# Who negates the row maximum: a four-column multiply moved from Vector to Scalar in a sliding-window attention block

## The chip, the cores and the metric

The kernel runs on the 8 cores of one Trainium2 chip. Every core computes 512 tokens of the output on its own; nothing is exchanged between cores. The time is that of the slowest core, in device microseconds (us). The engines of a core go by these names: TensorE is PE (its weight loads PEld), VectorE is DVE, ScalarE is ACT, GpSimd is POOL, SyncE is SP.

## The reference, cut to what matters

```python
c   = ((x * ys) @ w_cond) * d                    # ys = cond / sqrt(512), d = rsqrt(...)
q, k, v = c @ w_qkv                              # 16 heads of 32
scores = einsum(q, k) / sqrt(32)                 # each block of 128 queries sees 256 keys
scores = where(band_mask, scores, -1e30)         # exactly 128 keys are allowed per query
attn   = softmax(scores)                         # the part that the change touches
x   = x + (attn @ v) @ w_out
h_t = tanh(x_t @ Wx + b + h_(t-1) @ Wh)          # a recurrence over 2048 tokens
x   = x + relu(h @ W1 + b1) @ W2 + b2
```

All is float32. The softmax is exp(SCALE * s - SCALE * max(s)), divided by its row sum, with SCALE = 1/sqrt(32). So the exp needs, for every query and head, the number -SCALE * max(s) as its bias.

## The kernel before, in words

A core goes through three stages: the attention (to about 146 us), the recurrence in 37 rounds over many short runs at once (to about 287 us), and the feed-forward part. Each float32 product is made of three matmuls of rounded parts: a tensor has a `_hi` part, which ACT writes as a rounded copy, and a `_lo` part, the rest, which DVE makes by a subtraction.

The attention is a software pipeline written out by hand. Its work is cut into 17 units, one for four heads of a block of 128 queries; `UNIT_LIST` gives their order: four units of block 1, one unit for the 32 warm-up queries of block 0 (unit 4), then blocks 2, 3 and 4. The list `MAIN` (`rows` in the code) has a row of projections for each slot: slot 0 `v2`, slot 1 `v0`, slot 2 `v3`, slot 3 `xTB0 xTB1`, slot 4 `cTB0`, slot 5 `cTB1`, and so on. All engines walk the slots in this order, each in its own instruction queue:

- PE in slot s: `turn_probs(s-4)` (transposes, L1403), `probs_v(s-5)` (L1422), `scores(s)` (L1393), then the projections of the row. `scores(U)` first waits on `exp_done` for the exp of unit U-2, since there are two banks for scores.
- DVE in slot s: `mask(s-4)` (own_T and prev_T, L1011 and L1012), `max_of(s)`, the `_lo` parts of xT and x1T, `invert(s-1)` (L992, the reciprocal of the row sums), then the other `_lo` parts (cT L923, k and q L912, oT L906).
- ACT in slot s: the `_hi` parts of oT, xT, x1T and the xp copies (L716), then the four exps of unit s (L768), then the `_hi` parts of cT, q and k and the copy of v (L702).
- POOL: one large subtraction `w_x_lo` (L604), the two `q_apart` products (L612), then for each unit probs times row_inv (L621), as soon as `invert` is done.

`max_of(U)` takes scores in PSUM, 128x512: for block 1 it adds a bias (L979), then selects between own and previous keys by a mask (`copy_predicated`, L985), takes the maximum of each head (L986, to 128x4 in SBUF), and multiplies it by -SCALE (L987, 128x4 from SBUF to SBUF). The helper `own` makes DVE wait for each of its own results where the next instruction reads it.

Of the kernel before, what the change touches and what calls it, by code (L numbers as in the profile page):

```python
# [23 lines left out]
ALU = mybir.AluOpType  # L24
ACT = mybir.ActivationFunctionType
AX_X = mybir.AxisListType.X
# [43 lines left out]
def block_kernel(nc, xseq, cond, firsts, signs, w_cond, w_qkv, w_out, w_x, w_h, b_h, w1, b1, w2, b2, out):  # L70
# [25 lines left out]
    SCALE = float(HEAD) ** -0.5  # L96
# [155 lines left out]
    with ExitStack() as ctx:  # L252
        def sem(name):
            return ctx.enter_context(nc.semaphore(name))
# [33 lines left out]
        dve_step = sem("dve_step")  # L288
        select_gate = sem("select_gate")
        max_ready = sem("max_ready")  # L290
        exp_done = sem("exp_done")
        inv_ready = sem("inv_ready")
        norm_done = sem("norm_done")
# [93 lines left out]
        def block_of(U):  # L387

            return UNIT_LIST[U][0]
# [28 lines left out]
        def scores_of(U):  # L418

            all_s = score_bank[U % 2].rearrange("p b (h k) -> p (b h) k", h=2)  # L420
            first, second = all_s[:, :, 0:P], all_s[:, :, P:2 * P]
            return (all_s, second, first) if block_of(U) == 3 else (all_s, first, second)
# [230 lines left out]
        def _(act):  # L653
# [101 lines left out]
            for s, row in enumerate(rows):  # L755
                for item in row:
                    if item.kind == "oT" or item.kind in SOON:
                        emit(item)
                if s < UNITS:
                    U = s  # L760

                    act.wait_ge(max_ready, U + 1)
                    act.wait_ge(turn_done, CREDIT + U + 1 - 4)
                    if U == 0:

                        act.wait_ge(w_lo, BY_VECTOR)
                    for r in range(GH):
                        last = nc.scalar.activation(  # L768
                            probs[U % 4][:, r, :], scores_of(U)[1][:, r, :], ACT.Exp,
                            bias=neg_max[:, U % 4, r:r + 1], scale=SCALE, accum_out=row_sum[:, U % 4, r:r + 1])  # L770
                    last.then_inc(exp_done, 1)
                if s == W_H_SLOT:
                    act.wait_ge(w_h_in, 16)
                    nc.scalar.activation(w_h_hi[:, :, :], w_h_raw[:, :, :], ACT.Copy).then_inc(w_h_hi_set, 1)
                for item in row:
                    if item.kind != "oT" and item.kind not in SOON:
                        emit(item)
# [93 lines left out]
        def _(dve):  # L871
# [20 lines left out]
            def lo_part(item):  # L892
# [17 lines left out]
                if name in ("x1T", "q", "k"):  # L910
                    (rest, src), (rounded, _) = place_of(item, 1), place_of(item, 0)
                    last = nc.vector.tensor_tensor(rest, src, rounded.bitcast(F32), ALU.subtract)  # L912
                elif item.wide:
                    dst, factor = (xT, ys) if name == "xT" else (cT, demod)
                    src, to = (bank[:, PAD:], slice(0, WIDE)) if name == "xT" else (bank[:, 0:WIDE], slice(PAD, PAD + WIDE))
                    last = nc.vector.scalar_tensor_tensor(
                        out=dst[1][:, w, to], in0=src, scalar=factor[:, w:w + 1],
                        in1=dst[0][:, w, to].bitcast(F32), op0=ALU.mult, op1=ALU.subtract)
                else:
                    dst, factor = (xT, ys) if name == "xT" else (cT, demod)  # L920
                    for j in range(2):
                        c = 2 * w + j
                        last = nc.vector.scalar_tensor_tensor(  # L923
                            out=dst[1][:, c, 0:TT], in0=bank[:, j * TT:(j + 1) * TT], scalar=factor[:, c:c + 1],
                            in1=dst[0][:, c, 0:TT].bitcast(F32), op0=ALU.mult, op1=ALU.subtract)
# [41 lines left out]
            def own(ins):  # L967

                own_steps[0] += 1
                ins.then_inc(dve_step, 1)  # L970
                dve.wait_ge(dve_step, own_steps[0])

            def max_of(U):

                dve.wait_ge(scores_done, U + 1)
                _, prev, own_s = scores_of(U)
                if block_of(U) == 1:

                    own(nc.vector.tensor_scalar(prev, prev, before_seg[:, SEGS - 1:SEGS], None, ALU.add))  # L979
                if block_of(U) == 0:  # L980

                    dve.wait_ge(setup_gps, SET_HALO)
                dve.sem_inc(select_gate, 1)
                allowed = halo_pred if block_of(U) == 0 else own_pred
                own(nc.vector.copy_predicated(prev, allowed[:, :].unsqueeze(1).to_broadcast([P, GH, P]), own_s))  # L985
                own(nc.vector.reduce_max(row_max[:, U % 4, :], prev, AX_X))  # L986
                nc.vector.tensor_scalar(neg_max[:, U % 4, :], row_max[:, U % 4, :], -SCALE, None, ALU.mult)\  # L987
                    .then_inc(max_ready, 1)

            def invert(U):  # L990
                dve.wait_ge(exp_done, CREDIT + U + 1)
# [23 lines left out]
            for s, row in enumerate(rows):  # L1015
                if 0 <= s - LAG_T < UNITS:
                    mask(s - LAG_T)
                if s < UNITS:
                    max_of(s)
                for item in row:  # L1020
                    if item.kind in TURNS:
                        lo_part(item)
                if 0 <= s - 1 < UNITS:
                    invert(s - 1)
                for item in row:
                    if item.kind not in TURNS:
                        lo_part(item)
# [584 lines left out]
def build_program(nc, shapes):  # L1612
    args = [nc.dram_tensor(name, shape, F32, kind="ExternalInput").ap() for name, shape in shapes.items()]
    own = shapes["xseq"][0] // (CORES // 2)
    out = nc.dram_tensor("y", (own, shapes["xseq"][1]), F32, kind="ExternalOutput").ap()
    block_kernel(nc, *args, out)
# [38 lines left out]
```

## Time and profile before

| | |
|---|---|
| median of 3 runs | 380.88 us (379.95 to 381.04) |
| the profiled execution | 380.67 us |
| its slowest core (core 6), first to last instruction | 378.9 us |
| busy: PE, PEld | 94%, 85% of the span |
| busy: DVE, ACT, POOL | 63%, 47%, 12% |
| exps, L768: time | 24.0 us in 68 instructions |

The 1.8 us between 380.67 and 378.9 lie before the first and after the last instruction. Busy shares are means over stages with different limits, so what a change in the attention is worth is to be read from the rows of that stage. Rows of the timeline have a start, a duration, the engine, the line, the operation and its tiles with shapes; a bracket at the end is the idle time of that engine before it and what ended it. A line of the chain of waits is start, duration, engine, tile, line.

### The profile page before, as it was taken

Reading aid. Unit: us, or ns where it says so; the run is one execution under the profiler, and the core shown is the slowest. Engines: PE = TensorE matmul, PEld = TensorE weight load, DVE = VectorE, ACT = ScalarE, POOL = GpSimd, SP = SyncE. Lnnn points to the kernel's source line nnn. Section 1 sums busy time; section 2 is a strip of 40 time slices with the busy share of each in tenths; the row PEclk is TensorE's granted clock in tenths of the full one; section 3 lists DMA queues with packets and bytes.
Section 4 is the critical chain, followed back from the end, with each engine's and each line's share of the span. In section 5 each row is a group of like instructions: output and inputs, shape, how many; then the busy total and the mean of one; then the engine's idle time right before and its main releaser. Section 6 shows DMA issues by size and latency. Waiting matters only on the chain.

```text
span 378.9 us, 7124 instructions; the slowest of 8 cores (376.8 to 378.9 us)
## 1 busy us (share of the span) xinstructions
PE 357.1 (94%) x2710; PEld 320.7 (85%) x2710; DVE 240.5 (63%) x750; ACT 179.0 (47%) x608; POOL 45.5 (12%) x56
## 2 busy tenths in 40 slices
PE   1999989999999998999999999999999999999992
PEld 0699868788878778999999999999998888888871
DVE  0675697558778632788888888888788732233222
ACT  1646546342454634655656556565665233223210
POOL 2800082121232420000000000000001400000000
PEclk9999999999999998999999999999999999999999
DMA  6975000000008800670000000000000000000003
GB/s 181 322 166 146 2 2 0 2 2 2 2 1 267 291 2 0 189 257 2 2 0 3 2 1 3 2 0 3 0 3 30 0 0 2 0 0 3 0 1 118
DMA packets 11385, 18.97 MB, mean 50 GB/s; under 512 B 3952, under 2 KB 3952, under 8 KB 10832
## 3 DMA queue, kind: packets, MB, share of 16 engines
q1 hardware_dynamic: 10464, 17.66, 15.0%
q10 hardware_dynamic: 800, 0.53, 0.5%
q8 instruction: 23, 0.38, 0.4%
q0 software_dynamic: 80, 0.26, 0.2%
q14 instruction: 18, 0.15, 0.1%
HBM read 17.40 MB, written 1.05 MB: 49 GB/s over the span
## 4 chain that ended last, share of the span: by engine, by line
PE 83%; DVE 6%; ACT 4%; issue 3%; DMA 2%; ACTq 0%; DVEq 0%
PE ps L1461 24%; PE ps L1256 12%; PE ps L1258 11%; PE ps L1257 11%; PE ps L1466 8%; PE ps L1393 3%; ACT probs L768 2%; DMA x_nat<-xseq 2%; PE ps L1422 2%; PE ps L1449 2%; PE ps L1335 1%; PE ps L1357 1%; PE ps L1331 1%; DVE row_max L986 1%; PE ps L1403 1%
## 5 line engine op out<-in xcount | busy, mean ns | idle before, releaser
L1461 PE MATMUL ps<-states,w_h_hi 128*128 128x228 f32 (+2 forms) x576 | 129.9, 326 | 0.1
L1466 PE MATMUL ps<-states,w_h_lo 128*128 128x114 f32 (+2 forms) x541 | 119.9, 222 | 0.0
L1461 PEld LDWEIGHTS ps<-states,w_h_hi 128*128 128x128 f32 x576 | 107.4, 191 | 0.2 <-DVE states L1061 0.2
L1466 PEld LDWEIGHTS ps<-states,w_h_lo 128*128 128x128 f32 x541 | 104.0, 192 | 0.0
L789 ACT ACTIVATE states<-pre 128x114 fp32r<-128x114 f32 (+2 forms) x144 | 43.0, 299 | 52.8 <-DVE pre L1054 46.9
L1061 DVE TENSOR_TENSOR states<-pre,states 128x114 fp32r<-128x114 f32 (+2 forms) x148 | 40.3, 273 | 14.8 <-ACT pre L792 10.4
L1048 DVE TENSOR_TENSOR pre<-ps,xp 128x114 f32<-128x114 f32 (+2 forms) x144 | 36.2, 271 | 11.0 <-PE ps L1466 10.8
L810 ACT ACTIVATE hid_tmp<-ps,b_T 128x206 f32<-128x206 f32 x32 | 16.8, 634 | 54.1 <-PE ps L1258 54.1
L792 ACT ACTIVATE pre<-pre 128x114 f32<-128x114 f32 (+2 forms) x144 | 40.5, 282 | 0.0
L768 ACT ACTIVATE probs<-ps,neg_max 128x128 f32<-128x128 f32 x68 | 24.0, 367 | 34.7 <-DVE neg_max L987 29.9
L1054 DVE TENSOR_TENSOR pre<-pre,ps 128x114 f32<-128x114 f32 (+2 forms) x144 | 38.4, 267 | 1.2
L1156 DVE CAST hid_hi<-hid_tmp 128x512 fp32r<-128x512 f32 x16 | 8.0, 501 | 47.0 <-ACT hid_tmp L813 47.0
L1256 PE MATMUL ps<-states,w_hi_sb 128*128 128x512 f32 (+2 forms) x68 | 25.9, 382 | 0.0
L1257 PE MATMUL ps<-states,w_hi_sb 128*128 128x512 f32 (+2 forms) x68 | 25.9, 381 | 0.0
L1258 PE MATMUL ps<-states,w_lo_sb 128*128 128x512 f32 (+2 forms) x68 | 25.9, 380 | 0.0
L1256 PE MATMUL ps<-w_hi_sb,hid_hi 128*128 128x512 f32 x64 | 25.1, 392 | 0.0
L1258 PE MATMUL ps<-w_hi_sb,hid_lo 128*128 128x512 f32 x64 | 24.9, 390 | 0.0
L1257 PE MATMUL ps<-w_lo_sb,hid_hi 128*128 128x512 f32 x64 | 24.9, 389 | 0.0
L621 POOL TENSOR_TENSOR probs<-probs,row_inv 128x512 f32<-128x512 f32 x17 | 17.7, 1041 | 55.8 <-DVE row_inv L992 55.8
L632 POOL DMA_DIRECT2D b_rows<-b x1 | 0.7, 701 | 154.5 <-DVE off L1149 154.5
L1256 PE MATMUL ps<-cT_hi,w_qkv_hi 128*128 128x256 f32 (+2 forms) x56 | 17.2, 307 | 0.0
L1257 PE MATMUL ps<-cT_lo,w_qkv_hi 128*128 128x256 f32 (+2 forms) x56 | 16.9, 301 | 0.0
(208 smaller groups left out, 712.6 us busy)
## 6 DMA issues: line engine op xcount, KB each, us to landing
w_raw<-w SPq DMA_DIRECT2D x8, 1024.0 KB, 13.3
stage_probs<-w_cond SPq DMA_DIRECT2D x4, 256.0 KB, 8.3
stage_own<-w_qkv SPq DMA_DIRECT2D x1, 1024.0 KB, 10.8
stage_q<-w_qkv SPq DMA_DIRECT2D x1, 1024.0 KB, 13.2
stage_v<-w_qkv SPq DMA_DIRECT2D x1, 1024.0 KB, 15.5
stage_probs<-w_out SPq DMA_DIRECT2D x8, 128.0 KB, 3.7
stage_own<-w_x SPq DMA_DIRECT2D x1, 1024.0 KB, 8.7
w_h_raw<-w_h SPq DMA_DIRECT2D x1, 1024.0 KB, 8.0
```

Of the source, the lines that this page charges most:

```text
L621: nc.gpsimd.tensor_tensor(probs[U % 4][:, :, :], probs[U % 4][:, :, :], row_inv[:, U % 4, :].unsqueeze(2).to_broadcast([P, GH, P]), ALU.mu ...
L768: last = nc.scalar.activation(probs[U % 4][:, r, :], scores_of(U)[1][:, r, :], ACT.Exp, bias=neg_max[:, U % 4, r:r + 1], scale=SCALE, accu ...
L789: rounded = nc.scalar.activation(state(s + 1, m, 0, cols), pre[:, m, cols], ACT.Tanh)
L792: nc.scalar.activation(pre[:, m, cols], pre[:, m, cols], ACT.Tanh).then_inc(t_done, 1)
L1048: nc.vector.tensor_tensor(pre[:, m, columns(s)], step_bank[s % 2][m][:, 0, columns(s)], xp_of(s, columns(s))[:, m, :], ALU.add).then_inc(h ...
L1054: nc.vector.tensor_tensor(pre[:, m, columns(s)], pre[:, m, columns(s)], step_bank[s % 2][m][:, 1, columns(s)], ALU.add).then_inc(pre_ready, 1)
L1061: nc.vector.tensor_tensor(now[:, 1, :], pre[:, m, cols], now[:, 0, :].bitcast(F32), ALU.subtract)\
L1256: nc.tensor.matmul(dst, a[0], b[0], start=first, stop=False, tile_position=at)
L1257: nc.tensor.matmul(dst, a[0], b[1], start=False, stop=False, tile_position=at)
L1258: return nc.tensor.matmul(dst, a[1], b[0], start=False, stop=last, tile_position=at)
L1461: nc.tensor.matmul(sums[m][:, :, cols], w_h_hi[:, k, m * P:(m + 1) * P], state(s, k, slice(0, 2), cols), start=(taken[m] == 0 and not lo_w ...
L1466: last = nc.tensor.matmul(sums[m][:, 0, cols], w_h_lo_sb[:, k, m * P:(m + 1) * P], state(s, k, 0, cols), start=False, stop=(taken[m] == DC))
```

## The change

ACT gets the multiplication: an `activation` with the function Copy and scale -SCALE, from `row_max` to `neg_max`, 128x4, ahead of the four exps of each unit. Since the exps read `neg_max` as their bias, ACT waits for its own result through a new semaphore, `max_turned`. On DVE the multiplication falls away, and with it the wait for the reduce (`own` around it), since the reduce itself now signals `max_ready`.

```diff
@@ scalar engine, for each unit U
                         act.wait_ge(w_lo, BY_VECTOR)
+                    nc.scalar.activation(neg_max[:, U % 4, :], row_max[:, U % 4, :], ACT.Copy, scale=-SCALE)\
+                        .then_inc(max_turned, 1)
+                    act.wait_ge(max_turned, U + 1)
                     for r in range(GH):
@@ vector engine, max_of(U)
-                own(nc.vector.reduce_max(row_max[:, U % 4, :], prev, AX_X))
-                nc.vector.tensor_scalar(neg_max[:, U % 4, :], row_max[:, U % 4, :], -SCALE, None, ALU.mult)\
-                    .then_inc(max_ready, 1)
+                nc.vector.reduce_max(row_max[:, U % 4, :], prev, AX_X).then_inc(max_ready, 1)
```

How the queues read at two places. On ACT, around the exps of units 0 and 1 (slots 0 and 1), before:

```order
L667 ACTIVATE w_x_hi<-stage_own 128x2048 [waits w_in5]
L768 ACTIVATE probs_75,row_sum<-ps,neg_max 128x128 [waits turn_done,w_lo,max_ready,flags_set]
L768 ACTIVATE probs_75,row_sum<-ps,neg_max 128x128 x3
L702 ACTIVATE v_nat<-ps 128x512 [waits work_full]
L768 ACTIVATE probs_76,row_sum<-ps,neg_max 128x128 [waits turn_done,max_ready]
```

and with the change:

```order
L668 ACTIVATE w_x_hi<-stage_own 128x2048 [waits w_in5]
L768 ACTIVATE neg_max<-row_max 128x4 [waits turn_done,w_lo,max_ready,flags_set]
L772 ACTIVATE probs_75,row_sum<-ps,neg_max 128x128 [waits max_turned]
L772 ACTIVATE probs_75,row_sum<-ps,neg_max 128x128 x3
L703 ACTIVATE v_nat<-ps 128x512 [waits work_full]
L768 ACTIVATE neg_max<-row_max 128x4 [waits turn_done,max_ready]
L772 ACTIVATE probs_76,row_sum<-ps,neg_max 128x128 [waits max_turned]
```

The waits that stood on the first exp now stand on the small copy; the first exp has a wait on ACT's own copy. On DVE, the end of unit 2 and unit 3 (slots 2 and 3), before:

```order
L992 RECIPROCAL row_inv<-row_sum 128x4 [waits exp_done]
L979 TENSOR_SCALAR ps<-ps,before 128x4x128 [waits scores_done]
L985 COPY_PREDICATED ps<-own_pred,ps 128x4x128 [waits dve_step]
L986 TENSOR_REDUCE row_max<-ps 128x4 [waits dve_step]
L987 TENSOR_SCALAR neg_max<-row_max 128x4 [waits dve_step]
L923 SCALAR_TENSOR_TENSOR xT_lo<-ps,ys,xT_hi 128x256 [waits split_hi]
```

and with the change:

```order
L994 RECIPROCAL row_inv<-row_sum 128x4 [waits exp_done]
L983 TENSOR_SCALAR ps<-ps,before 128x4x128 [waits scores_done]
L989 COPY_PREDICATED ps<-own_pred,ps 128x4x128 [waits dve_step]
L990 TENSOR_REDUCE row_max<-ps 128x4 [waits dve_step]
L927 SCALAR_TENSOR_TENSOR xT_lo<-ps,ys,xT_hi 128x256 [waits split_hi]
```

The multiplication is gone, and so is the wait on the reduce's own result; `xT_lo` follows the reduce directly. Nothing else moves on any engine.

## Rows read from the trace of the kernel before

**Rows 1.** Chain of waits, slots 3 to 8: start us, us, piece.
```profile
60.29 0.70 DVE row_max L986
61.09 1.65 DVE xT_lo L923 x4
...
70.55 0.70 DVE row_max L986
71.74 1.24 ACT probs L768 x7
...
74.62 0.60 DVE own_T L1011
75.22 0.60 DVE prev_T L1012
...
76.45 0.70 DVE row_max L986
...
87.41 0.70 DVE row_max L986
```

**Rows 2.** Timeline of PE, the starts of scores(2) and scores(3).
```profile
52.28 0.39 PE L1258 MATMUL ps<-w_qkv_hi,cT_lo 128*128 128x512 f32 x1
53.76 0.39 PE L1393 MATMUL ps<-kT_hi,qT_hi 32*128 32x256 f32 x2 [1.09 <-ACT probs L768]
...
57.32 0.39 PE L1258 MATMUL ps<-w_qkv_hi,cT_lo 128*128 128x512 f32 x1
57.64 0.39 PE L1393 MATMUL ps<-kT_hi,qT_hi 32*128 32x256 f32 x2
```

**Rows 3.** Timeline of DVE, the end of unit 0 and the start of unit 2.
```profile
47.99 0.69 DVE L986 TENSOR_REDUCE row_max<-ps 128x4 f32<-128x512 f32 x1
48.72 3.40 DVE L987 TENSOR_SCALAR neg_max<-row_max 128x4 f32<-128x4 f32 x1
...
54.78 0.76 DVE L979 TENSOR_SCALAR ps<-ps,before 128x512 f32<-128x512 f32 x1
```

**Rows 4.** Line L987 on core 7, all units: ns min/median/max.
```profile
L987 DVE TENSOR_SCALAR neg_max<-row_max x17: 170/170/3395, 46.7 to 122.8; 128x4 f32<-128x4 f32 x17
```

**Rows 5.** Timeline of POOL at the same time.
```profile
47.49 4.60 POOL L604 TENSOR_TENSOR w_x_lo<-stage_own,w_x_hi 128x2048 fp32r<-128x2048 f32 x1 [28.92 <-ACT w_x_hi L667]
...
54.71 1.04 POOL L621 TENSOR_TENSOR probs<-probs,row_inv 128x512 f32<-128x512 f32 x1 [0.18 <-DVE row_inv L992]
```

**Rows 6.** Timeline of ACT, the first exp of unit 0.
```profile
52.20 0.37 ACT L768 ACTIVATE probs<-ps,neg_max 128x128 f32<-128x128 f32 x1 [4.80 <-issue]
```

**Rows 7.** Timeline of DVE and ACT, unit 5, behind the reduce at 70.55.
```profile
71.27 0.17 DVE L987 TENSOR_SCALAR neg_max<-row_max 128x4 f32<-128x4 f32 x1
71.35 0.17 DVE L992 RECIPROCAL row_inv<-row_sum 128x4 f32<-128x4 f32 x1
71.48 0.37 ACT L768 ACTIVATE probs<-ps,neg_max 128x128 f32<-128x128 f32 x1 [3.67 <-DVE neg_max L987]
```

**Rows 8.** Line L742 on ACT, a small operation of 128x4: ns min/median/max.
```profile
L742 ACT ACTIVATE demod<-demod_sq x1: 205/205/205, 19.3 to 19.3; 128x4 f32<-128x4 f32 x1
```

**Rows 9.** Timeline, slots 8 and 9: DVE after unit 8, an ACT copy.
```profile
88.30 0.66 DVE L906 TENSOR_TENSOR oT_lo<-ps,oT_hi 128x512 fp32r<-128x512 f32 x1
...
91.37 0.28 ACT L682 ACTIVATE oT_hi<-ps 128x128 fp32r<-128x128 f32 x1 [1.04 <-PE ps L1422]
```

**Rows 10.** Timeline, slots 16 and 17: the first exp of unit 16, then PE.
```profile
125.13 0.38 ACT L768 ACTIVATE probs<-ps,neg_max 128x128 f32<-128x128 f32 x1
...
128.01 0.42 PE L1422 MATMUL ps<-prev_T,v_nat 128*32 128x128 f32 x8 [0.80 <-DVE oT_lo L906]
```

**Rows 11.** Span of two cores and their mean granted clock.
```profile
core 0: 378.3 us, clock 0.993
...
core 6: 378.9 us, clock 0.993
```

**Rows 12.** Busy time of core 6 in a stretch; its granted clock is third from the end.
```profile
146.00:148.00 2.00, 2.00 (x12) 2.00 (x11) 0.75 (x9) 1.36 (x5) 0.00 (x0) 0.50 0.00 0
```

More of the change, by code:

```diff
@@ L290, in block_kernel @@
         max_ready = sem("max_ready")
+        max_turned = sem("max_turned")
         exp_done = sem("exp_done")
```

## The prediction

> **What bounds the kernel now.** I read the page's busy shares first: PE 94% of the span, so a change to a 0.17 us multiplication can matter only where PE waits, or where the chain that PE follows runs over DVE and ACT. Then I read the chain of waits in order of time. From slot 3 to slot 8 it is not on PE: it goes round DVE and ACT. A reduce on DVE (70.55) leads to the exps on ACT, those to the rounded copy on ACT, that to the `_lo` part on DVE, then both masks, the next selection and the next reduce (76.45) [rows 1]. One round is 5.90 us, and every piece of it counts. After slot 8 the chain lies on PE up to unit 16. Third, the timeline of PE, for its idle brackets. The largest is 1.09 us, before scores(2), and it waits for the exp of unit 0 [rows 2]. Fourth, why that exp is late: it starts at 52.20 [rows 6], 0.08 us after the end of the multiplication of unit 0, which started at 48.72 and took 3.40 us [rows 3]. The same instruction takes 0.170 us as a median; core 7 shows the same single long one (3.395) [rows 4], so this is no accident of one core. What is special about unit 0 is POOL: its `w_x_lo` runs from 47.49 to 52.09 [rows 5], and the multiplication ends 0.03 us after it.
>
> The reader is to see that the multiplication was held by POOL's operation, and that the reduce just before it (47.99, 0.69 us, its usual length) was not, though POOL was already running [rows 3, 5]. Likewise L979, which takes its data from PSUM, ran its 0.76 us from 54.78 inside a POOL operation that ran from 54.71 to 55.75 [rows 3, 5]. So what POOL holds up here is a Vector operation from SBUF to SBUF, not those on PSUM.
> The Trainium skill, "SBUF — State Buffer", section "Who interferes with whom", states this as a lock: a port pair shared by VectorE and GpSimd, taken by a tensor_scalar from SBUF to SBUF, not by a reduce, and never waited for by ScalarE. The trace agrees with the first two (3.40 us against 0.69 us); the third no row here shows.
>
> **The change part by part.**
>
> *Term 1, unit 0.* DVE no longer has the held instruction. Its reduce ends at 48.68; ACT is idle then (its bracket is 4.80 us long [rows 6]), multiplies in about 0.2 us and starts the exps at about 49.0 instead of 52.20. Scores(2) started 1.56 us after the first exp (53.76 - 52.20 [rows 2, 6]), so it could start at 50.5. PE is then still in its v0 matmuls, whose last starts at 52.28. Between the last of such matmuls and the scores PE needs 0.32 us where it doesn't wait (57.32 to 57.64), here it took 1.48 (52.28 to 53.76) [rows 2]. Gain 1.48 - 0.32 = **1.16 us**; the other two of the three microseconds are slack. Does the gain live on? Behind scores(2) come the maximum of unit 2, its exps, the copy of v3, the transposes of xTB1 and scores(3); each is released by the one before, and L979 of unit 2 starts at 54.78, right behind scores(2) [rows 3]. DVE has time for unit 1 before: L979, selection and reduce are some 2.3 us of work, and scores(1) come a whole slot of PE ahead of scores(2). So all shifts by 1.16.
>
> *Terms 2 and 3, DVE without its own wait.* At unit 3 the chain stays on DVE: reduce at 60.29, `xT_lo` at 61.09, 0.80 us apart, with wait and multiplication between [rows 1]. Where DVE goes from one 128x512 operation to the next without a wait they start 0.60 us apart (74.62, 75.22 [rows 1]). Gain 0.80 - 0.60 = **0.20**. At unit 8 the chain goes from the reduce (87.41 [rows 1]) over the reciprocal to `oT_lo` (88.30 [rows 9]), 0.89 us; left are 0.60 + 0.08 for the reciprocal (71.27 to 71.35 [rows 7]) = 0.68. Gain **0.21**. Bound from the other side: if the next operation can't start before the reduce is over, only the 0.08 of the multiplication goes, and each gain is 0.08.
> The Trainium skill, "VectorE: DVE Perf Modes", section "The DRAIN you can't avoid", speaks for that bound: the next operation waits until the pipe is empty, and a semaphore in between costs nothing extra. By it the sum below would be 0.25 us smaller; the 0.60 us above, shorter than the operation itself, speak against it.
>
> *Term 4, four links over ACT.* At units 4 to 7 the chain goes reduce, ACT. Now: reduce start to first exp 71.48 - 70.55 = 0.93 us [rows 1, 7]. Then: reduce 0.69, signal to ACT 0.04 (71.27 + 0.17 = 71.44 to 71.48 [rows 7]), the copy, ACT's wait for itself, for which I take the same 0.04. The copy of 128x4 isn't in this trace; nearest is L742, the same shape with another function, 0.205 us [rows 8]. Bounds: 0.17, what DVE takes [rows 7], and 0.28, an ACT copy of 128x128 [rows 9]. 0.69 + 0.04 + 0.205 + 0.04 = 0.975, so +0.045 a link (+0.01 to +0.12), four links **+0.18** (0.04 to 0.48).
> The Trainium skill, "ScalarE: Activation LUTs", section "Rules for kernel authors", gives multiplications to VectorE. As a rule for each unit it fits this term, and were it all, the time would rise by terms 4 and 5.
>
> *Term 5, unit 16.* Here ACT doesn't wait for DVE: the exps start at 125.13 right behind the xp copies, and what they release ends PE's wait of 0.80 us at 128.01 [rows 10]. The copy and the self-wait stand in between: 0.205 + 0.04 = **+0.25** (0.17 to 0.32).
>
> *At nothing.* In the other units the longer way to the exp lies under PE's continuous work between 89 and 128 us. The chain reaches PE there 0.2 us later relative to PE than before, and PE has no idle bracket in between that names it. Without that cover each unit would cost +0.045. No DMA and no POOL instruction changes place; Copy stands among the exps already.
>
> Sum: -1.16 - 0.20 - 0.21 + 0.18 + 0.25 = **-1.14 us**. Against the profiled execution 380.67 - 1.14 = 379.5; that execution is 0.21 below the median shown, from which the same sum gives 379.7. I state **379.6 us**.
>
> **The rivals.**
>
> *A, the reduce still holds DVE.* The wait is gone, but the next operation starts no sooner than the reduce ends; terms 2 and 3 are 0.08 each. For: no reduce in the trace is followed without a wait. Against: the 0.60 us of the masks. -1.16 - 0.16 + 0.18 + 0.25 = -0.89: 379.8 us.
>
> *B, unit 0 doesn't move.* The hold passes to the next DVE instruction, L979 of unit 1, or ACT's wait was its own (its bracket is labelled "issue"). Then the chain through unit 2 stays where it was and the whole of term 1 can go: +0.02, 380.7 us. Against: L979 inside a POOL operation at its usual length, and the 0.08 us between the end of the multiplication and the exp.
>
> *C, slower: ACT waits long for itself.* No row shows ACT waiting on its own semaphore. The price falls on five links (four of term 4, one of term 5). The sum reaches +1.14 when each costs (1.14 + 1.14) / 5 = 0.46 us more than I took, and from about that size the covered units begin to cost too. With 0.6: 380.67 - 1.14 + 3.0 = 382.5 us. Against: DVE's wait for itself costs 0.03 us (47.99 + 0.69 = 48.68 to 48.72 [rows 3]).
>
> *D, the clock.* Core 6 runs 146 to 148 us at half the granted clock, 1.2 of 2.4 GHz, after PE had idled; that alone costs 1.0 us [rows 12]. Which core falls may change when all is 1.1 us earlier. Without it on core 6, core 0 is the slowest of the two, 0.6 less [rows 11]: 379.0 us. With such a fall on core 0, 378.3 + 1.0 = 379.3, which is 0.4 more than 378.9: 380.0 us.
>
> **How the numbers follow.** Forecast 0.68, A 0.10, B 0.06, C 0.07, D 0.09 (both directions about equally). A difference of 0.3%, 1.14 us, is about what a measurement of this kernel can tell from no change, and the sum sits on it: my gain is 0.30% of 380.67. Of the forecast's 0.68 I give 0.39 to a larger gain and 0.29 to a smaller one; of A 0.03 and 0.07; B is the same; D 0.05 and 0.04; C slower. Faster 0.47, same 0.46, slower 0.07. The ends of the terms give -1.16 - 0.41 + 0.04 + 0.17 = -1.36 and -1.16 - 0.16 + 0.48 + 0.32 = -0.52, 379.3 to 380.2. The runs shown scatter over 1.1 us, D moves the time by half a microsecond either way, and B lies above: range 378.8 to 380.6.
>
> **What would show it.** Right: no long DVE instruction at 48.7; the first exp near 49.0; PE without an idle bracket before its scores near 52.6; reduce to `xT_lo` 0.60 apart (0.73 under A); reduce to exp 0.97 to 0.98 in units 4 to 7; the brackets before `L1335` and `L1266` near 89 and 74 still there; the one of 0.80 near 127 grown to about 1.0. Wrong: an ACT self-wait of some tenths (C), L979 of unit 1 still at 52 (B), or a new bracket on PE between 89 and 127 that names DVE or ACT.

## The result: 0.43% faster, the trace's share of it as summed

| | before | changed |
|---|---|---|
| median of all runs | 381.29 us | 380.26 us |
| lowest | 379.95 us | 378.66 us |
| ratio, with its 95% interval | | **0.9957 (0.9939 to 0.9976)** |
| profiled execution | 380.67 us | 379.70 us |
| spans of the cores | 376.8 to 378.9 us | 375.1 to 377.9 us |

The ratio leaves out executions in which a whole die ran slower (1 of 12 before, 5 of 12 with the change); the medians of all runs still hold them, which is why they lie closer together. 0.0043 x 381.3 is 1.6 us (0.9 to 2.3); the forecast was a gain of 1.14.

All that follows is read on one measure: from the start of scores(0) on PE to the start of the matmuls of unit 16 that wait for `oT_lo`. It leaves out when the inputs come in, which differs by some us between cores. PE on core 6, before, the start of scores(0) and three idle brackets (the row of unit 16 is in [rows 10]):

```profile
44.90 0.39 PE L1393 MATMUL ps<-kT_hi,qT_hi 32*128 32x256 f32 x2
...
62.02 0.39 PE L1266 MATMUL ps<-xT_hi,w_cond_hi 128*128 128x256 f32 x1 [0.22 <-DVE xT_lo L923]
...
73.76 0.39 PE L1266 MATMUL ps<-cT_hi,w_qkv_hi 128*128 128x256 f32 x1 [0.94 <-ACT cT_hi L695]
...
89.01 1.19 PE L1335 MATMUL ps<-w_out_hi,oT_lo 128*128 128x512 f32 x4 [0.53 <-DVE oT_lo L906]
```

128.01 - 44.90 = 83.11 us. The same core of the changed kernel, timeline of PE:

```profile
45.16 0.39 PE L1395 MATMUL ps<-kT_hi,qT_hi 32*128 32x256 f32 x2
...
52.56 0.39 PE L1260 MATMUL ps<-w_qkv_hi,cT_lo 128*128 128x512 f32 x1
52.88 0.38 PE L1395 MATMUL ps<-kT_hi,qT_hi 32*128 32x256 f32 x2
...
58.54 0.66 PE L1312 MATMUL ps<-ident,x_nat 128*128 128x128 f32 x4 [0.25 <-ACT v_nat L703]
...
72.72 0.39 PE L1268 MATMUL ps<-cT_hi,w_qkv_hi 128*128 128x256 f32 x1 [0.96 <-ACT cT_hi L696]
...
87.84 1.19 PE L1337 MATMUL ps<-w_out_hi,oT_lo 128*128 128x512 f32 x4 [0.37 <-DVE oT_lo L910]
...
127.12 0.43 PE L1424 MATMUL ps<-prev_T,v_nat 128*32 128x128 f32 x8 [1.04 <-DVE oT_lo L910]
```

127.12 - 45.16 = 81.96 us, so **1.15 us less**. Scores(2) follows the matmuls of v0 after 0.32 us, where it took 1.48 [rows 2], and has no bracket; at unit 16 the bracket has grown from 0.80 [rows 10] to 1.04. Over the eight cores the measure is 83.09 to 83.19 before and 81.90 to 82.01 after, apart from the cores whose clock fell on the way (83.64; 82.55 twice).

PE's brackets between the two ends give the same difference: 1.09, 0.19 (before the transposes of xTB1), 0.22, 0.94, 0.53 and 0.80 us before, 3.77 together; 0.25, 0.96, 0.37 and 1.04 with the change, 2.62 together. The brackets near 74 and 89 us are still there, and none is new between 89 and 127.

Why scores(2) no longer waits: POOL, ACT and DVE of the same core around unit 0.

```profile
47.75 4.61 POOL L605 TENSOR_TENSOR w_x_lo<-stage_own,w_x_hi 128x2048 fp32r<-128x2048 f32 x1 [28.86 <-ACT w_x_hi L668]
...
49.04 0.20 ACT L768 ACTIVATE neg_max<-row_max 128x4 f32<-128x4 f32 x1 [1.38 <-issue]
49.28 0.37 ACT L772 ACTIVATE probs<-ps,neg_max 128x128 f32<-128x128 f32 x1
...
48.27 0.69 DVE L990 TENSOR_REDUCE row_max<-ps 128x4 f32<-128x512 f32 x1
50.05 0.76 DVE L983 TENSOR_SCALAR ps<-ps,before 128x512 f32<-128x512 f32 x1 [1.09 <-PE ps L1395]
```

ACT's copy runs in its 0.20 us inside POOL's 4.61 us; the first exp starts 4.12 us after scores(0), before it was 7.30 (52.20 - 44.90). DVE goes on to unit 1 and even idles. This row now shows what none showed before: an ACT operation from SBUF to SBUF isn't held by POOL.

The other terms, units 3, 5, 8 and 16 on that core:

```profile
59.39 0.69 DVE L990 TENSOR_REDUCE row_max<-ps 128x4 f32<-128x512 f32 x1
59.99 1.65 DVE L927 SCALAR_TENSOR_TENSOR xT_lo<-ps,ys,xT_hi 128x256 fp32r<-128x256 f32 x4
...
69.47 0.69 DVE L990 TENSOR_REDUCE row_max<-ps 128x4 f32<-128x512 f32 x1
...
70.20 0.20 ACT L768 ACTIVATE neg_max<-row_max 128x4 f32<-128x4 f32 x1 [3.46 <-DVE row_max L990]
70.44 0.37 ACT L772 ACTIVATE probs<-ps,neg_max 128x128 f32<-128x128 f32 x1
...
86.43 0.69 DVE L990 TENSOR_REDUCE row_max<-ps 128x4 f32<-128x512 f32 x1
...
87.13 0.66 DVE L910 TENSOR_TENSOR oT_lo<-ps,oT_hi 128x512 fp32r<-128x512 f32 x1
...
124.00 0.22 ACT L768 ACTIVATE neg_max<-row_max 128x4 f32<-128x4 f32 x1
124.26 0.37 ACT L772 ACTIVATE probs<-ps,neg_max 128x128 f32<-128x128 f32 x1
```

Reduce to `xT_lo` 0.60 us (0.80 before), reduce to exp 0.97 (0.93), reduce to `oT_lo` 0.70 (0.89), and 0.26 in front of the exps of unit 16.

With -1.16 for unit 0 and 0.24 more in the bracket at unit 16 this adds up to -1.17, against 1.15 us less in the measure. The ratio says somewhat more, though its interval holds 1.15 us, and the profiled execution somewhat less (0.97 us). Experiments 8 and 9 look at the clock as a reason.

### The profile page after: what moved, and what is told of

The parts are those of the page before. It is cut to its first block, busy times and chain, and to the rows that moved or that the text cites. A ratio compares the mean times of both kernels' runs of the same rounds, so it can differ in the third digit from the quotient of the medians.

```text
span 377.9 us, 7124 instructions; the slowest of 8 cores (375.1 to 377.9 us)
## 1 busy us (share of the span) xinstructions
PE 357.8 (95%) x2710; PEld 321.9 (85%) x2710; DVE 234.6 (62%) x733; ACT 182.6 (48%) x625; POOL 45.9 (12%) x56
## 4 chain that ended last, share of the span: by engine, by line
PE 89%; DVE 4%; ACT 3%; DMA 2%; issue 1%; ACTq 0%; DVEq 0%
PE ps L1463 25%; PE ps L1258 13%; PE ps L1260 13%; PE ps L1259 13%; PE ps L1468 8%; PE ps L1395 3%; DMA x_nat<-xseq 2%; PE ps L1424 2%; PE ps L1451 2%; PE ps L1333 1%; PE ps L1405 1%; PE ps L1334 1%; PE ps L1337 1%; PE ps L1359 1%; ACT probs L772 1%; PE ps L1268 1%
## 5 line engine op out<-in xcount | busy, mean ns | idle before, releaser
L768 ACT ACTIVATE neg_max<-row_max 128x4 f32<-128x4 f32 x17 | 3.5, 206 | 29.4 <-DVE row_max L990 28.1
```

## Experiments

In the following the two theories are: **T**, unit 0 gives 1.16 us, and the other four terms cancel; and the rivals named with each. "The measure" is scores(0) to unit 16. An edit is against the changed kernel unless it says otherwise.

**1. Unit 0 back on Vector.**

```diff
+        ON_ACT = [1, 2, ..., 16]
-                nc.vector.reduce_max(row_max[:, U % 4, :], prev, AX_X).then_inc(max_ready, 1)
+                if U in ON_ACT:
+                    nc.vector.reduce_max(row_max[:, U % 4, :], prev, AX_X).then_inc(max_ready, 1)
+                else:
+                    own(nc.vector.reduce_max(row_max[:, U % 4, :], prev, AX_X))
+                    nc.vector.tensor_scalar(neg_max[:, U % 4, :], row_max[:, U % 4, :], -SCALE, None, ALU.mult)\
+                        .then_inc(max_ready, 1)
```

> The changed kernel, but in unit 0 Vector multiplies again; units 1 to 16 stay on Scalar. I measure from the start of scores(0) on PE to PE's bracket at unit 16 that waits for oT_lo, on a core whose clock does not fall in between: 83.11 us before, 81.96 after. Theory (term 1 is the gain, the other four terms cancel): the long multiplication of 3.4 us is back, PE's bracket of 1.1 us before scores(2) too, 83.1 us, time the same as before within 0.1 us. Rival (the gain comes from Vector's shorter way in all 17 units): 16/17 of it stay, 82.0 us, time 1.1 us below before.

Ratio to before 1.0006 (0.9995 to 1.0017). The measure is 83.08 to 83.14 us on all eight cores. Core 6, DVE and PE:

```profile
48.95 3.40 DVE L996 TENSOR_SCALAR neg_max<-row_max 128x4 f32<-128x4 f32 x1
...
54.00 0.39 PE L1402 MATMUL ps<-kT_hi,qT_hi 32*128 32x256 f32 x2 [1.09 <-ACT probs L774]
```

The long multiplication and the bracket are back, and the whole gain is gone. Terms 2 to 5 together are 83.09 - 83.11 = -0.02 us; summed, they were +0.02.

**2. Unit 0 alone on Scalar** (`ON_ACT = [0]`).

> Only unit 0 multiplies on Scalar, units 1 to 16 on Vector as before. Theory: the bracket before scores(2) is gone, 83.11 - 1.16 = 81.95 us in the same measure, time 1.16 us below before, so ratio 0.997. Rival (gain spread over the units): 83.0 us, ratio 1.000. If the ratio of the changed kernel, 0.9957, holds more than the 1.15 us of its trace, this kernel shows whether that comes with unit 0.

Ratio 0.9959 (0.9946 to 0.9972), as good as the whole change. The measure is 81.93 to 81.98 us on the seven cores without an early fall of the clock: 1.16 less. The line of the multiplications that stay on DVE, core 0:

```profile
L996 DVE TENSOR_SCALAR neg_max<-row_max x16: 170/170/1232, 51.1 to 122.5; 128x4 f32<-128x4 f32 x16
```

One of the 16 is long here: unit 1's, now early enough to run into POOL's first `q_apart` product. It is hidden: DVE still idles for 0.19 us before its next operation on scores. So the hold can move to the next multiplication; the change as it was made rules that out.

**3. POOL's operation in four** (the kernel before; all multiplications on Vector).

```diff
-                nc.gpsimd.tensor_tensor(parts[i][2][1], parts[i][0], parts[i][2][0].bitcast(F32),
-                                        ALU.subtract).then_inc(w_lo_late, 1)
+                for k in range(DC):
+                    last = nc.gpsimd.tensor_tensor(parts[i][2][1][:, k, :], parts[i][0][:, k, :],
+                                                   parts[i][2][0][:, k, :].bitcast(F32), ALU.subtract)
+                last.then_inc(w_lo_late, 1)
```

> The kernel before, all multiplications on Vector; POOL makes w_x_lo in four pieces of 128x512 instead of one of 128x2048. Theory (POOL's running instruction holds the multiplication): it is held only to the end of one piece, 0.2 to 1.3 us long instead of 3.4, the bracket before scores(2) is gone, 81.95 us, ratio 0.997. Rival (POOL keeps Vector out until its whole work is done, or the length is a matter of a first execution): still 3.4 us or more, 83.1 us, ratio 1.000.

Ratio 0.9962 (0.9947 to 0.9976); the measure is 81.94 to 82.02 us. POOL and DVE, core 0:

```profile
48.21 5.06 POOL L605 TENSOR_TENSOR w_x_lo<-stage_own,w_x_hi 128x512 fp32r<-128x512 f32 x4 [28.86 <-ACT w_x_hi L669]
53.22 1.27 POOL L614 TENSOR_TENSOR q_apart_hi<-qT_hi,q_mask 128x512 fp32r<-128x512 f32 x1
...
49.45 0.17 DVE L989 TENSOR_SCALAR neg_max<-row_max 128x4 f32<-128x4 f32 x1
...
52.86 0.44 DVE L989 TENSOR_SCALAR neg_max<-row_max 128x4 f32<-128x4 f32 x1
```

A quarter of 5.06 us is 1.27: unit 0's multiplication fell, by its place in time, at the end of the first piece and wasn't held at all; unit 1's was held for 0.27 us, to the end of the fourth (53.27). It ended at 53.30, although POOL's next instruction started at 53.22. What holds Vector is POOL's running instruction, and it can be made short; the four pieces take POOL 5.06 us where one took 4.61.

**4. The maxima through PSUM** (the kernel before; unit 0 only).

```diff
+                maxima = o_bank[:, 0, 0:GH] if U == 0 else row_max[:, U % 4, :]
-                own(nc.vector.reduce_max(row_max[:, U % 4, :], prev, AX_X))
-                nc.vector.tensor_scalar(neg_max[:, U % 4, :], row_max[:, U % 4, :], -SCALE, None, ALU.mult)\
+                own(nc.vector.reduce_max(maxima, prev, AX_X))
+                nc.vector.tensor_scalar(neg_max[:, U % 4, :], maxima, -SCALE, None, ALU.mult)\
```

> The kernel before, all multiplications on Vector; in unit 0 the reduce leaves its maxima in PSUM (in the bank for o, unused until slot 5) and the multiplication reads them there and writes to SBUF. Theory (held is only Vector's operation from SBUF to SBUF): 0.17 to 0.25 us long inside POOL's 4.6 us, bracket before scores(2) gone, 81.95 us, ratio 0.997. Rival (any small Vector operation that writes SBUF is held by POOL, or unit 0's multiplication is slow as such): 3.4 us, 83.1 us, ratio 1.000.

Ratio 0.9946 (0.9931 to 0.9962); the measure is 81.96 to 82.01 us. POOL and DVE, core 0:

```profile
47.06 4.61 POOL L604 TENSOR_TENSOR w_x_lo<-stage_own,w_x_hi 128x2048 fp32r<-128x2048 f32 x1 [28.90 <-ACT w_x_hi L667]
...
48.31 0.16 DVE L988 TENSOR_SCALAR neg_max<-ps 128x4 f32<-128x4 f32 x1
...
51.73 1.20 DVE L988 TENSOR_SCALAR neg_max<-row_max 128x4 f32<-128x4 f32 x1
```

The same multiplication on the same engine at the same moment takes 0.16 us when it reads PSUM, though it writes SBUF and POOL is in the middle of its operation. Unit 1's, from SBUF, takes 1.20, beside POOL's next instruction, `q_apart_hi`, which ran from 51.60 to 52.90. This settles what is held: Vector's tensor_scalar from SBUF to SBUF, and not every small operation that writes SBUF.

**5. Vector still waits for its reduce.**

```diff
                 nc.vector.reduce_max(row_max[:, U % 4, :], prev, AX_X).then_inc(max_ready, 1)
+                dve.wait_ge(max_ready, U + 1)
```

> The changed kernel, but Vector waits for its own reduce before it goes on, as it did before; it still doesn't multiply. Theory (terms 2 and 3 are mostly the wait): reduce to xT_lo 0.73 us apart instead of 0.60, the same behind unit 8, so 0.12 longer twice; scores(0) to the bracket at unit 16: 81.95 + 0.25 = 82.2 us on a core whose clock does not fall. Rival (the next operation is held by the reduce itself, with or without a wait): 0.60 us stays, 81.95 us.

One execution. The measure is 82.15 to 82.30 us, 0.25 above the changed kernel. DVE of core 1 at unit 3:

```profile
59.17 0.69 DVE L990 TENSOR_REDUCE row_max<-ps 128x4 f32<-128x512 f32 x1
59.90 1.27 DVE L927 SCALAR_TENSOR_TENSOR xT_lo<-ps,ys,xT_hi 128x256 fp32r<-128x256 f32 x3
```

0.73 against 0.60 us. Rival A is refuted: without the wait the next operation does start before the reduce has ended.

**6. The copy on Scalar twice in each unit.**

```diff
+                    for turn in range(2):
-                    nc.scalar.activation(...).then_inc(max_turned, 1)
-                    act.wait_ge(max_turned, U + 1)
+                        nc.scalar.activation(...).then_inc(max_turned, 1)
+                        act.wait_ge(max_turned, 2 * U + turn + 1)
```

> The changed kernel with the copy on Scalar made twice in each unit, each with its own wait. Each link over Scalar gets 0.205 + 0.035 = 0.24 us more. Theory (five links carry a price, one each at units 4 to 7 and one at unit 16, and all other units are covered): 81.95 + 1.2 = 83.15 us, up to 0.25 more if unit 2, whose exp now ends PE's bracket of 0.25 us before the transposes of xTB1, carries one too; the bracket at unit 16 grows from 1.04 to 1.28. Rival (small Scalar operations overlap with what stands around them): below 82.5 us. Second rival (the cover between 89 and 127 us is thin): new brackets there, above 83.6 us.

One execution. The measure is 83.11 to 83.14 us on the three cores without a fall of the clock before unit 16: +1.17. PE and ACT, core 0:

```profile
50.37 0.44 ACT L769 ACTIVATE neg_max<-row_max 128x4 f32<-128x4 f32 x2 [1.37 <-issue]
50.85 0.37 ACT L773 ACTIVATE probs<-ps,neg_max 128x128 f32<-128x128 f32 x1
...
129.62 0.43 PE L1425 MATMUL ps<-prev_T,v_nat 128*32 128x128 f32 x8 [1.28 <-DVE oT_lo L911]
```

Two copies take 0.44 us, the exps start 0.04 later: 0.24 us for each extra copy with its wait. 1.17 / 0.24 is 4.9 links of the 17; that fits the five that were counted carrying the price and the others being covered, and the bracket at unit 16 is the expected 1.28.

**7. Each unit where it is cheapest** (`ON_ACT = [0, 3, 8]`).

> Scalar multiplies only in units 0, 3 and 8, where the chain stays on Vector or Vector is held; Vector multiplies in all others, where the chain goes over to Scalar. Theory: terms 1, 2 and 3 without 4 and 5, 83.11 - 1.16 - 0.20 - 0.19 = 81.56 us, 0.4 less than the changed kernel; time 1.55 us below before by the trace alone, ratio 0.996, and 0.9945 or less if the clock falls on fewer cores here too. Rival (the terms don't add up, since PE takes over as the bound once 1.16 are gone): 81.95 us, as with unit 0 alone.

Ratio to before **0.9931 (0.9919 to 0.9944)**; the measure is 81.57 to 81.68 us, 1.5 less than before and 0.4 less than with the change. Against before this is clear of the noise. Against the changed kernel the intervals of the two ratios overlap, but the measures don't (81.57 to 81.68 and 81.90 to 82.01). The terms add up, and the order is set per unit: where the chain stays on Vector, the multiplication belongs on Scalar; where it goes over to Scalar, on Vector.

**8. PE filled where it had idled.**

```diff
+                if U == 2:
+                    for _ in range(5):
+                        nc.tensor.matmul(score_bank[U % 2][:, 0, :], w_qkv_s[0][:, 0, 0:P], w_qkv_s[0][:, 0, D:2 * D],
+                                         start=True, stop=True)
```

> The changed kernel; PE makes five extra matmuls of 512 columns ahead of scores(2), into the bank that scores(2) then overwrites, some 1.15 us of work where PE idled 1.09 before. scores(0) to unit 16: 81.95 + 1.15 = 83.1 us, as before. This is for the clock: in the traces of before and of unit 0 back on Vector, 5 of 8 cores ran near 145 us at half clock for 3 us; in the four kernels without the bracket 2, 3 (one of these twice), 0 and 0 of 8. Theory I (the idle bracket itself matters): here few cores fall, 0 to 2 of 8, and the core spans are only 1.15 us above the changed kernel's. Theory II (what matters is where in time PE's later idle brackets lie, 1.15 us later or earlier): 4 to 6 of 8 fall, the spans are like before, ratio 1.000.

Ratio 1.0001 (0.9989 to 1.0014). PE, core 0:

```profile
52.67 1.29 PE L1389 MATMUL ps<-w_qkv_hi 128*128 128x512 f32 x5
53.89 0.38 PE L1399 MATMUL ps<-kT_hi,qT_hi 32*128 32x256 f32 x2
```

The measure is 83.03 to 83.16 us. In 10 executions 50 of 80 cores had a mean granted clock under 0.9945; in the changed kernel 8 of 56. In the trace 3 of the 8 cores ran at half clock near 145 us, where theory II expected 4 to 6 and theory I 0 to 2. The ratio and the 50 of 80 speak for theory II: not the idle bracket at unit 0, but how late the rest comes.

**9. The same filling ahead of scores(0)** (`if U == 0` in the edit of 8).

> The changed kernel, with the same five extra matmuls on PE, but ahead of scores(0) instead of scores(2). All of the attention and what follows comes 1.15 us later after PE's first work; the distances from scores(0) on stay those of the changed kernel: 81.95 us to unit 16. For the clock: in 33 executions of before 157 of 264 cores had a mean granted clock under 0.9945, in 10 of the kernel filled at unit 2 50 of 80, in 7 of the changed kernel 8 of 56. Theory II-a (what counts is the distance from the attention's start to PE's late idle brackets): few here, under 3 in 10 of the cores. Theory II-b (it is the distance from PE's first work): 5 to 7 in 10, as before, ratio near 1.000. In both the spans without a fall are 1.15 us above the changed kernel's if the start is not hidden by a wait.

Ratio 0.9996 (0.9983 to 1.0009). The measure is that of the changed kernel (81.91 to 81.94 us, seven cores), scores(0) starts later (at 45.4 us against 44.2, means of eight cores), and again 50 of 80 cores are under 0.9945. Core 1 in the stretch with PE's late brackets; the granted clock is third from the end:

```profile
142.00:144.00 2.00, 0.94 (x6) 0.76 (x7) 0.56 (x2) 0.60 (x1) 0.00 (x0) 1.00 0.00 0
144.00:146.00 2.00, 2.00 (x13) 2.00 (x12) 0.27 (x1) 0.00 (x0) 0.00 (x0) 0.60 0.00 0
146.00:148.00 2.00, 2.00 (x12) 2.00 (x11) 0.93 (x9) 1.36 (x5) 0.00 (x0) 0.55 0.00 0
```

PE idles in two brackets of 0.87 and 0.78 us that end at 142.28 and 143.69, and the clock goes down to half, 1.2 GHz, after them; on cores 2, 3, 6 and 7 it stays at 2.4 GHz there. Theory II-b fits: what counts is the distance to something before scores(0).

How often the clock fell, by the mean granted clock over the executions that the ratios use (experiments 5 and 6: one), and by the cores at half clock between 140 and 148 us in each kernel's one trace:

| kernel | late part | cores under 0.9945 | at half clock in the trace |
|---|---|---|---|
| before | | 231 of 384 | 5 of 8 |
| 1, unit 0 on Vector | as before | 50 of 72 | 5 of 8 |
| 6, two copies | as before | 7 of 8 | 5 of 8 |
| 8, filled at unit 2 | as before | 50 of 80 | 3 of 8 |
| 9, filled at unit 0 | as before | 50 of 80 | 4 of 8 |
| changed | 1.15 earlier | 8 of 56 | 2 of 8 |
| 2, only unit 0 | 1.16 earlier | 8 of 88 | 3 of 8 |
| 3 and 4 | 1.13 earlier | 5 of 88 | 0 of 16 |
| 5, Vector waits | 0.9 earlier | 2 of 8 | 2 of 8 |
| 7, mixed | 1.5 earlier | 8 of 48 | 0 of 8 |

The mean is a rough stand-in for a fall near 145 us. Falls near 73 us and at the end of the program, after 370 us, lower it too: core 0 in the trace of before has 0.993 and fell only at the end. The traces show the same direction, 22 of 40 cores against 7 of 48.

## Why the prediction was right, and where it wasn't

- **Term 1, 1.16 us: right in place, size and cause.** Experiment 1 takes it away, 2 gives it alone, 3 and 4 give it with Vector still multiplying. The Trainium skill's lock ("SBUF — State Buffer", "Who interferes with whom") fits all of them, and its third point, that ScalarE never waits for it, now has its row.
- **Terms 2 and 3, 0.20 and 0.21: measured 0.20 and 0.19.** Experiment 5 shows 0.25 us for the two waits. The Trainium skill's "VectorE: DVE Perf Modes", section "The DRAIN you can't avoid", holds that a semaphore in between costs nothing extra; here the wait costs 0.13 us at each place (0.73 against 0.60), and the measurement decides. The prediction read that section as speaking for rival A. It also says that a next operation that is not held starts earlier, and with that the trace agrees: `xT_lo` starts 0.09 us before the reduce has ended.
- **Term 4, +0.18: measured +0.14** (0.97 against 0.93, four times at 0.03 to 0.04). The stand-in of 0.205 us for the copy was right (0.205 as a median on core 6), the self-wait is 0.04. Vector's wait for itself, which rival C gives as 0.03, is 0.04 by its rows as well (48.68 to 48.72). Rival C is out.
- **Term 5, +0.25: measured 0.24** in the bracket. Its lower bound of 0.17 left the self-wait out; with it, it is 0.21.
- **"At nothing": right,** but for a detail. Unit 2's exp ends a bracket on PE before the transposes of xTB1 (0.19 before, 0.25 now); the chain there runs beside it on DVE, so it costs nothing. Experiment 6 stretches the bracket to 0.49 and the sum still has five links.
- **Rival D, the clock: the step that missed.** I called its two directions about equally likely. They aren't: where the late part lay before, 6 cores in 10 are under 0.9945; in the kernels with it 1.13 to 1.16 us earlier about 1 in 10. The size was too small as well. I took 1.0 us from one stretch of 2 us [rows 12], but the half clock reaches into the stretches on both sides of it: from scores(0) to the recurrence it is 106.6 us on the cores that fall near 145 us and 105.1 on those that don't, before, so a fall costs 1.5 us (core 5, which also fell near 73 us, took 107.1). And rows 11 leave out core 2, with 378.8 us: without a fall on core 6 alone the kernel would have been 0.1 us faster and not 0.6.
- **How much of the gain is the clock's: not shown.** The mean core span went from 377.91 to 376.37, 1.54 us, give or take 0.3, of which the trace explains 1.15. Rarer falls go the right way for the other 0.4; 1.5 us times the difference of the shares in the traces is an estimate of 0.6. The 0.997 of my sum still lies in the interval of the ratio, and in those of experiments 2 and 3, but not in that of experiment 4. In the profiled execution core 0 is the slowest, and fell twice, near 73 and near 145 us:

```profile
core 0: 377.9 us, clock 0.989
...
core 6: 376.8 us, clock 0.997
```

- **The time.** 379.6 was forecast; the profiled execution took 379.7 and the runs of the changed kernel that the ratio uses have a median of 379.7. That it fits so closely is in part luck: I started from executions of 380.67 and 380.88, while the 48 of before that the ratios use have a median of 381.1, and the larger gain made up for the low start.

What stays open is what the late brackets' distance is counted from. Experiments 8 and 9 place it ahead of scores(0); whether it is PE's first work or the launch wasn't tried. That rare falls go with the shift is seen in all these kernels; why a shift of 1.15 us does it isn't shown.

## To carry to other kernels

A tiny Vector operation from SBUF to SBUF beside a long GpSimd operation can cost what is left of the latter (3.40 us for 0.17, beside 4.60); look for a maximum far from the median in a line's durations before looking at the mean. Cut the GpSimd operation, read from PSUM, or hand the small one to ScalarE, and take the means that leaves the other links of the chain alone: moving one unit of 17 was worth the whole change, and three of 17 more. Where the chain changes engines from stage to stage, decide for each stage which engine carries the extra operation.

## What the runs showed of the hardware that was not expected

- Where PE's two idle brackets near 143 us came 1.13 to 1.16 us earlier, at the same lengths, the share of cores with a mean granted clock under 0.9945 went from 60% to between 6% and 14%. Filling PE with as much work elsewhere (experiments 8 and 9) brought the 60% back, and took the whole gain.
- A Vector operation of 128x512 that follows a reduce without a wait starts 0.09 us before the reduce has ended; with a wait on the reduce it starts 0.04 after.
- Vector's held operation is let in between two GpSimd operations that stand back to back in GpSimd's queue (52.86 to 53.30 in experiment 3, with the next GpSimd operation starting at 53.22): it waits for the running instruction, and not for the queue.
